# Attention scores of the first half between the sums of the last two token tiles

### What does this kernel compute?

```python
def _L1_xattn_ref(hidden_states, memory_tokens, memory_mask):
    ...
    scores = jnp.einsum('bsd,bmd->bsm', hidden_states, memory_tokens) * scale
    ...
    scores = jnp.where(memory_mask[:, None, :], scores, neg_inf)
    attn = jax.nn.softmax(scores, axis=-1)
    readout = jnp.einsum('bsm,bmd->bsd', attn, memory_tokens)
    ...
    out = jnp.where(valid_b[:, None, None], readout, jnp.zeros_like(readout))
    return out
...
x = x + _L0_xattn_ref(_layernorm(x, axis=-1), itok_BxS_13_99985, ctx_2048, ctx_2048, ctx_2048)
x = x + _L0_ffn_ref(_layernorm(x, axis=-1), ...)
x = x + _L1_xattn_ref(_layernorm(x, axis=-1), ctx_2048, mask_BxS2_bk0)
x = x + _L1_ffn_ref(_layernorm(x, axis=-1), ...)
```

### Which lines change?

The loops over tiles on ScalarE, VectorE and TensorE are written out in another order; no operation is added or left out. On VectorE the second score and the normalization of tile 4 stand between the sums of tiles 6 and 7, and the scores of tiles 2 and 3 right behind the last moments. On TensorE the first half's turns and its first two readouts stand ahead of the turn of the second half's norms. ScalarE's exponentials, copies and normalizations follow that order.

```diff
--- before.py
+++ after.py
@@ -845,32 +845,44 @@
                      .then_inc(diag_done, 1)
             a.activation(warm[:, :], neghalf[:, :], ACT.Exp)
 
+            def exps(t):
+                a.wait_ge(sc_done, t + 1)
+                a.activation(ex[:, t, :], negsc[:, t, :], ACT.Exp, bias=negmax[:, t:t + 1], scale=-1.0,
+                             accum_out=esum[:, t:t + 1]).then_inc(e_done, 1)
+
+            def exps_turned(t):
+                a.wait_ge(eT_done, t + 1)
+                a.activation(exT[:, t, :, :], ps[:, 2 + t % 2, 0:M].rearrange("p (c q) -> p c q", c=FC),
+                             ACT.Copy).then_inc(eT_copied, 1)
+
             norm_odd(2, 0)
             norm_odd(2, 1)
             turned_whole(2, 0)
-            for i in range(NT + 2):
-                if i < NT:
-                    a.wait_ge(sc_done, i + 1)
-                    a.activation(ex[:, i, :], negsc[:, i, :], ACT.Exp, bias=negmax[:, i:i + 1], scale=-1.0,
-                                 accum_out=esum[:, i:i + 1]).then_inc(e_done, 1)
-                if i == 0:
-                    norm_odd(2, 2)
-                    norm_odd(2, 3)
-                if i >= 1 and i - 1 < NT:
-                    t = i - 1
-                    a.wait_ge(eT_done, t + 1)
-                    a.activation(exT[:, t, :, :], ps[:, 2 + t % 2, 0:M].rearrange("p (c q) -> p c q", c=FC),
-                                 ACT.Copy).then_inc(eT_copied, 1)
-                if i == 1:
-                    turned_whole(2, 1)
-                if i == 3:
-
-                    round_gate_up(1, 0, 0, False)
-
-                if i in (5, 7, 9):
-                    norm_odd(3, (i - 5) // 2)
-                if i == 8:
-                    turned_both(3, 0)
+            exps(0)
+            norm_odd(2, 2)
+            exps_turned(0)
+            exps(1)
+            exps_turned(1)
+            exps(2)
+            exps(3)
+            norm_odd(2, 3)
+            exps_turned(2)
+            turned_whole(2, 1)
+            exps_turned(3)
+            round_gate_up(1, 0, 0, False)
+            exps(4)
+            exps(5)
+            exps_turned(4)
+            norm_odd(3, 0)
+            exps(6)
+            exps_turned(5)
+            norm_odd(3, 1)
+            exps(7)
+            exps_turned(6)
+            exps_turned(7)
+            turned_both(3, 0)
+            norm_odd(3, 2)
+
             def logits_out(h):
 
                 r = slice(TH * h, TH * h + TH)
@@ -1318,13 +1330,21 @@
                 if p == 0:
                     v.wait_ge(w_pick_done, 2)
                     v.wait_ge(x_shared, NP)
-                for t in (2 * p, 2 * p + 1):
-                    v.wait_ge(y_loaded[t], 16)
-                    for k in range(KD):
-                        if k:
-                            v.wait_ge(y_part, KD * t + k)
-                        v.scalar_tensor_tensor(x[:, t, :], y_in[:, t, k, :], w_pick[:, t, k:k + 1], x[:, t, :],
-                                               ALU.mult, ALU.add).then_inc(y_part, 1)
+                combine_tile(2 * p)
+                combine_tile(2 * p + 1)
+                combine_end(p)
+
+            def combine_tile(t):
+
+                v.wait_ge(y_loaded[t], 16)
+                for k in range(KD):
+                    if k:
+                        v.wait_ge(y_part, KD * t + k)
+                    v.scalar_tensor_tensor(x[:, t, :], y_in[:, t, k, :], w_pick[:, t, k:k + 1], x[:, t, :],
+                                           ALU.mult, ALU.add).then_inc(y_part, 1)
+
+            def combine_end(p):
+
                 v.wait_ge(y_part, 2 * KD * p + 2 * KD)
                 v.wait_ge(y_sum, p + 1)
                 v.tensor_tensor(x[:, 2 * p:2 * p + 2, :], x[:, 2 * p:2 * p + 2, :],
@@ -1339,41 +1359,59 @@
             combine(2)
             moments(2, 2)
 
-            for i in range(NT + 4):
-                if i < NT:
-                    b = i // 2
-                    v.wait_ge(s_done, i + 1)
-                    v.tensor_tensor_reduce(out=negsc[:, i, :], in0=ps[:, i % 2, 0:M], in1=mask_big[:, b, :],
-                                           scale=-float(D) ** -0.5, scalar=3e38, op0=ALU.add, op1=ALU.min,
-                                           accum_out=negmax[:, i:i + 1]).then_inc(sc_done, 1)
-                if i == 0:
-                    combine(3)
-                    moments(2, 3)
-                    norm_even(2, 2)
-                if i == 1:
-                    norm_even(2, 3)
-                if i == 4:
-                    rest_gate_up(1, 0, 0)
-                if i >= 3 and i - 3 < NT:
-                    t = i - 3
-                    p = t // 2
-                    if t % 2 == 0:
-
-                        v.wait_ge(e_done, t + 2)
-                        v.reciprocal(erec[:, t:t + 2], esum[:, t:t + 2]).then_inc(rec_done, 1)
-                        v.wait_ge(rec_done, p + 1)
-                        v.tensor_scalar(escale[:, t:t + 2], erec[:, t:t + 2], valid[:, p:p + 1], None,
-                                        ALU.mult).then_inc(escale_done, 1)
-                        v.wait_ge(escale_done, p + 1)
-                    v.wait_ge(pv_done, t + 1)
-                    v.scalar_tensor_tensor(x[:, t, :], y_bank(t % 2, t // TH)[:, 0:D], escale[:, t:t + 1], x[:, t, :],
-                                           ALU.mult, ALU.add).then_inc(x_new[3], 1)
-                    if t % 2 == 1:
-                        moments(3, p)
-                if i in (5, 7, 9):
-                    norm_even(3, (i - 5) // 2)
-                if i == 9:
-                    turned_lo(3, 0)
+            def neg_scores(t):
+
+                v.wait_ge(s_done, t + 1)
+                v.tensor_tensor_reduce(out=negsc[:, t, :], in0=ps[:, t % 2, 0:M], in1=mask_big[:, t // 2, :],
+                                       scale=-float(D) ** -0.5, scalar=3e38, op0=ALU.add, op1=ALU.min,
+                                       accum_out=negmax[:, t:t + 1]).then_inc(sc_done, 1)
+
+            def add_read(t):
+
+                p = t // 2
+                if t % 2 == 0:
+                    v.wait_ge(e_done, t + 2)
+                    v.reciprocal(erec[:, t:t + 2], esum[:, t:t + 2]).then_inc(rec_done, 1)
+                    v.wait_ge(rec_done, p + 1)
+                    v.tensor_scalar(escale[:, t:t + 2], erec[:, t:t + 2], valid[:, p:p + 1], None,
+                                    ALU.mult).then_inc(escale_done, 1)
+                    v.wait_ge(escale_done, p + 1)
+                v.wait_ge(pv_done, t + 1)
+                v.scalar_tensor_tensor(x[:, t, :], y_bank(t % 2, t // TH)[:, 0:D], escale[:, t:t + 1], x[:, t, :],
+                                       ALU.mult, ALU.add).then_inc(x_new[3], 1)
+
+
+            neg_scores(0)
+            combine_tile(6)
+            neg_scores(1)
+            norm_even(2, 2)
+            combine_tile(7)
+            combine_end(3)
+            moments(2, 3)
+            neg_scores(2)
+            neg_scores(3)
+            norm_even(2, 3)
+            add_read(0)
+            add_read(1)
+            moments(3, 0)
+            neg_scores(4)
+            rest_gate_up(1, 0, 0)
+            add_read(2)
+            neg_scores(5)
+            norm_even(3, 0)
+            add_read(3)
+            moments(3, 1)
+            neg_scores(6)
+            norm_even(3, 1)
+            neg_scores(7)
+            add_read(4)
+            add_read(5)
+            moments(3, 2)
+            add_read(6)
+            norm_even(3, 2)
+            turned_lo(3, 0)
+            add_read(7)
+            moments(3, 3)
 
             def route1(h):
 
@@ -1875,17 +1913,27 @@
 
             score(0)
             score(1)
-            for t in range(2, NT + 3):
+            score(2)
+            turn_exp(0)
+            score(3)
+            readout(0)
+            turn_exp(1)
+            readout(1)
+            turn_exp(2)
+            turn_exp(3)
+            turn_norm(2, 1)
+            readout(2)
+            readout(3)
+            score(4)
+            score(5)
+            for t in range(6, NT + 3):
                 if t < NT:
                     score(t)
-                if t - 2 < NT and t >= 2:
+                if t - 2 < NT:
                     turn_exp(t - 2)
-                if t == 2:
-                    turn_norm(2, 1)
-                if t >= 3:
+                if t - 3 >= TH:
                     readout(t - 3)
                 if t == NT:
-
                     turn_norm(3, 0)
 
             logits1(0)
```

### What does the profiler show before the change?

How to read it: one execution, slowest core, us unless ns; L and a number is a source line. 1 busy time by engine, 2 the same in 40 slices (tenths; PEclk the granted TensorE clock), 3 DMA queues, 4 the chain that set the end, 5 groups by cost and what they waited for, 6 DMA issues and landing times.

```text
span 369.4 us, 6411 instructions
## 1 busy us (share of the span) xinstructions
PE 320.4 (87%) x1658; PEld 258.3 (70%) x1658; DVE 250.7 (68%) x804; ACT 166.6 (45%) x426; POOL 171.1 (46%) x205
## 2 busy tenths in 40 slices
PE   6898988889998999999699999988599695999910
PEld 5686767777777888888588687876488563887700
DVE  4899885679645665565378877738858687676615
ACT  3645445463055666666344333552167611565300
POOL 4355763200277656537777665703203105746530
PEclk9999999899699999999999999999989969999985
DMA  7998001089948322213322224789791101312247
GB/s 236 410 426 338 4 2 58 0 291 328 285 136 271 98 76 87 84 45 99 103 100 102 86 87 149 255 325 410 259 308 62 58 0 59 112 62 85 77 151 257
DMA packets 24530, 58.92 MB, mean 159 GB/s; under 512 B 3120, under 2 KB 16560, under 8 KB 23216
## 3 DMA queue, kind: packets, MB, share of 16 engines
q1 hardware_dynamic: 18352, 41.73, 31.7%
q0 software_dynamic: 6144, 16.79, 13.5%
HBM read 38.58 MB, written 11.53 MB: 136 GB/s over the span
## 4 chain that ended last, share of the span: by engine, by line
PE 57%; DVE 18%; POOL 6%; DMA 6%; ACT 5%; issue 5%; ACTq 1%; DVEq 0%; POOLq 0%; SPq 0%
PE ps L1773 22%; PE ps L1788 10%; PE ps L1764 4%; DMA y_in<-ye_dram 3%; PE ps L1781 3%; POOL ye_dram L620 2%; PE ps L1519 2%; PE ps L1520 2%; PE ps L1521 2%; PE ps L1739 2%; POOL act_lo L591 2%; PE ps L1853 2%; PE ps L1634 2%; DVE stats L916 2%; PE ps L1550 2%
## 5 line engine op out<-in xcount | busy, mean ns | idle before, releaser
L1773 PE MATMUL ps<-wx,xs 128*128 x408 | 107.3, 386 | 3.6 <-ACT xs L801 2.2
L613 POOL DMA_INDIRECT xg<-hn_dram,row_from x64 | 61.2, 956 | 71.2 <-DVE row_from L1134 26.1
L1773 PEld LDWEIGHTS ps<-wx,xs 128*128 128x128 f32 x408 | 73.1, 192 | 13.8 <-issue 6.5
L620 POOL DMA_INDIRECT ye_dram<-y_pack,row_to x64 | 62.9, 982 | 39.0 <-DVE y_pack L1267 27.1
L1788 PE MATMUL ps<-wx,actT_e 128*128 x204 | 62.0, 386 | 0.0
L1246 DVE COPY actT_e<-ps 128x128 f32<-128x128 f32 x102 | 29.6, 290 | 43.3 <-PE ps L1781 42.5
L1267 DVE SCALAR_TENSOR_TENSOR y_pack<-ps,in_item,y_pack 128x256 f32 x102 | 49.2, 483 | 12.9 <-issue 7.7
L801 ACT ACTIVATE xs<-xgT 128x256 f32 x102 | 42.2, 414 | 13.7 <-issue 3.9
L793 ACT ACTIVATE xgT<-ps 128x256 f32<-128x256 f32 x64 | 24.5, 383 | 48.3 <-PE ps L1764 47.8
L809 ACT ACTIVATE sil_e<-ps 128x128 f32<-128x128 f32 x102 | 28.2, 276 | 37.6 <-PE ps L1773 37.5
L1788 PEld LDWEIGHTS ps<-wx,actT_e 128*128 128x128 f32 x204 | 30.7, 191 | 8.0 <-issue 0.7
(11 more groups left out here) (223 smaller groups left out, 562.2 us busy)
## 6 DMA issues: line engine op xcount, KB each, us to landing
wx<-wx_dram SPq DMA_DIRECT2D x10, 1536.0 KB, 12.9
y_in<-ye_dram SPq DMA_DIRECT2D x8, 768.0 KB, 9.0
y_pack<-zeros SPq DMA_DIRECT2D x1, 3584.0 KB, 15.4
hn_dram<-hn SPq DMA_DIRECT2D x4, 512.0 KB, 2.6
y_pack<-zeros SPq DMA_DIRECT2D x1, 2048.0 KB, 13.6
y_in<-ye_dram SPq DMA_DIRECT2D x4, 512.0 KB, 5.4
y_pack<-zeros SPq DMA_DIRECT2D x1, 1536.0 KB, 7.2
w_raw<-w_dram SPq DMA_DIRECT2D x3, 384.0 KB, 8.2
```

The lines of the kernel that those rows point to most:

```text
L613: pool.indirect_dma_start(out=xg[:, n % NG, :], out_offset=None, in_=hn_dram, in_offset=bass.IndirectOffsetOnAxis(ap=g.row_from[:, c:c + 1 ...
L620: pool.indirect_dma_start(out=g.rows, out_offset=bass.IndirectOffsetOnAxis(ap=g.row_to[:, c:c + 1], axis=0), in_=g.y_pack[:, D * c:D * c + ...
L1773: mm = pe.matmul(ps[:, 2 + n % 2, 0:2 * P], xs[:, n % 2, P * c:P * c + P], g.wx[:, bass.ds(at + 2 * P * c, 2 * P)], start=(c == 0), stop=( ...
```

### How long did it take before?

| What | Value |
|---|---|
| Time, median of 3 runs | 370.39 us (369.17 to 371.28) |
| Profiled execution, its own time | 371.24 us |
| Span in the profile | 369.4 us |
| TensorE matmuls busy | 320.4 us (87%) |
| VectorE busy | 250.7 us (68%) |
| ScalarE busy | 166.6 us (45%) |
| GpSimd busy | 171.1 us (46%) |
| Chain that ended last | PE 57%, DVE 18%, POOL 6%, DMA 6%, ACT 5%, issue 5% |

### What was expected?

VectorE and TensorE were taken to limit in turns; 3.9 us moved out of TensorE's full stretch, less 0.8, about 1 and about 1 us, left about 1.1 us off 370.39 us: 369.3 us, range 367.4 to 371.2.

### Did it help?

Run time went down by 0.63%.

The changed kernel takes 368.7 us (median of 22 runs, 366.22 to 373.6); the kernel before, also 22 runs, takes 371.25 us (three runs had put it at 370.39 us). The ratio is 0.9937, with a 95% interval of 0.9916 to 0.9958, so the change made it about 0.6% faster. The profiled execution has a span of 367.2 us against 369.4 us.

What follows compares the result with a forecast made beforehand.

Steps and rivals of the forecast that it cites:

- TensorE as the limit from 268 us on: TensorE has no free moment from 268 to 283 us; moving work ahead takes about 3.9 us out of that stretch.
- The deductions: Losses in the stage set against the 3.9 us: 0.8 us, about 1 us and about 1 us, leaving about 1.1 us.
- later moments: A score (0.42 us) and a normalization (0.41 us) on VectorE ahead of the last moments delay them some 0.8 us.
- ScalarE's new order: Two exponentials before the last odd normalization, and the turned half before the fourth readout's copy, cost about 1 us.
- VectorE's waits: VectorE, the limit after score 4 with about 12 us of operations, loses about 1 us to waits.
- The score of tile 4: On TensorE behind the fourth readout, claimed at about 272.7 us, no earlier than before.
- The rival: TensorE idles in more places, its clock halves for most of 268 to 283 us: about 372.4 us; slower by over 0.5%: 0.12.
- What follows the stage: Routing, placing and experts behind the last moments: a chain claimed to move along with their end, about 1.1 us sooner.

### Why the time came near the forecast, but not for the forecast reason

The main cause of the gain is TensorE's clock. Before, TensorE stood for 3.57 us until the second half's norms arrived, turned the first of them in 0.63 us at the full clock, and then ran at a granted clock of 0.50 from 268 to 271 us, where a score took 1.91 us instead of 1.03 us and the other norm turns were slow as well. In the changed kernel attention work of the first half stands in that wait, TensorE never waits longer than 0.56 us from 262 to 270 us, and the clock is 1.00 throughout. With the old order kept and only 14 unused matmuls put into the wait, the stage from the moments of tiles 4 and 5 to the last moments shrank from 26.83 to 25.51 us; the change brings it to 24.89 us. So 1.32 of the 1.94 us are the clock alone, about two thirds, and the new order is worth the other 0.62 us at the same clock. These are figures of one profiled execution of each kernel. The whole times bear out the clock's part: with the 14 unused matmuls the ratio to the kernel before is 0.9951 (0.9923 to 0.9979), with the change 0.9937 (0.9916 to 0.9958). They don't show the order's own part, as the two intervals overlap.

The Trainium skill puts it this way in "TensorE: Matmul & The Clock Gate", part 1, under "What's actually happening": "the default state is throttled, and activity releases the throttle." The traces agree with it: unused matmuls in the wait were enough to hold the clock at 1.00 from 268 to 271 us.

**TensorE as the limit from 268 us on.** The forecast read that stretch as full of work, because TensorE was busy for 15.00 of 15 us, and took out 3.9 us of work at its fast durations. This step failed: 3 us of those 15 ran at half clock, and a busy engine at half clock is not an engine with that much work. The mean of 0.89 stood in the same row and was used only for the risk. The 3.9 us were too many even at the full clock: one score, two readouts and three turns moved, and a score at 274.09 us, a turn at 274.95 us, a readout at 275.17 us and the next score at 276.04 us in the trace of before show them following each other 0.86, 0.22 and 0.87 us apart, which makes about 3.3 us. The 1.03 us taken for each includes its overlap with the next.

**The deductions.** Of the 3.9 us, 2.8 were to go to later moments (0.8), to ScalarE's new order (about 1) and to VectorE's waits (about 1), which left 1.1 us as the gain. The later moments came nearly as forecast: from the moments of tiles 4 and 5 to those of tiles 6 and 7 it now takes 6.74 us (260.05 to 266.79 us) against 6.08 us (260.16 to 266.24 us), 0.66 us more. The other two were not measured one by one. Their result is: at an equal clock the new order with all its costs brings 0.62 us, not 1.1 us. The term that was left out, 1.32 us, is larger than the gain forecast, and so the stage gained 1.94 us and the kernel 0.6%. That is the case to which the forecast had given 0.25, faster by over 0.5%, though the interval reaches down to 0.42%. That 368.7 us lies only 0.6 us below the 369.3 us forecast is in part luck: the forecast took 1.1 us off the 370.39 us of three runs, and 22 runs put the kernel before at 371.25 us. The gain itself, 2.3 us by the ratio, is about twice the one forecast.

**The score of tile 4.** The forecast had it no earlier than before, at about 272.7 us, behind the fourth readout, which waits for ScalarE to copy the whole turned half first. The chain of waits of the changed kernel (start us, us, what) shows that order:

```profile
269.63 1.08 ACT hT L679 x2
270.72 0.29 ACT exT L855
...
271.05 1.13 PE ps L1910 x4
...
272.18 0.88 PE ps L1891 x4
```

It begins at 272.18 us, and the negation of its score at 273.08 us, as good as before, when it was 273.21 us by this row of VectorE's timeline:

```profile
273.21 0.42 DVE L1346 CUSTOM_DVE_ANT_0 negsc<-ps,mask_big 128x256 f32<-128x256 f32 x1 [0.31 <-PE ps L1853]
```

The gain lies behind it: from there to the end of the last moments it takes 11.86 us instead of 13.78 us, because the first half's turns and readouts are out of the way, and VectorE with its waits for GpSimd (0.81 and 0.19 us) sets the pace, as forecast. VectorE still stands 2.63 us for that score, so the new order isn't tight either. That the gain shows only there doesn't speak against the clock. With the old order and 14 unused matmuls in the wait, that negation came 11.72 us after the begin of the stage, against 13.05 us before and 13.03 us with the change, and the rest took 13.79 us. So at the same clock the new order costs 1.31 us ahead of this negation and saves 1.93 us behind it, which leaves the 0.62 us. What the full clock gives ahead of it is used up by the costs of the new order.

**The rival.** The strongest way to slower was that TensorE would stand in more places and its clock would fall for most of the stage. The mechanism exists, but the forecast had its sign wrong for this change: it was the kernel before that paid for it. The changed order is near that edge, though. With only its first two readouts put back behind the norm turns, TensorE stood for 3.03 us, the clock was 0.50 from 268 to 274 us, and the stage of the profiled execution took 28.58 us, longer than before the change; with the same two readouts done at both places it took 25.88 us.

**What follows the stage.** The forecast had it move along. It did: 82.26 us against 82.41 us.

Open is how long the clock stays low from one execution to the next. With the two readouts put back the kernel as a whole is not slower than before, ratio 0.9993 (0.9961 to 1.0026), although the stage of its profiled execution is 1.75 us longer. That execution took 373.8 us, the longest of ten with a median of 370.9 us; the profiled one with the readouts at both places took 368.59 us, the shortest of ten with a median of 369.09 us. The medians differ by 1.81 us where the two stages differ by 2.70 us, so the stage of 28.58 us is likely not the usual one; a single profile can't tell.

### What carries over to other kernels?

A busy share of 100% on TensorE is to be read together with the granted clock of the same stretch; where it is under 1.00, look for the wait in front of it, and price that wait with the slow durations behind it. When useful work can be moved into such a wait, its worth is what it takes off the full stretch, less what the new order costs elsewhere (0.62 us net here), and the clock that it holds up (1.32 us); a run with unused matmuls in the wait, sized by their spacing in a trace, tells the two apart before anything is reordered. Moving only a part, so that a wait of some 3 us is left elsewhere, can lose all that the move brings: with two readouts put back the ratio was 0.9993.

### What was not expected of the hardware?

The low clock began at another point and lasted differently long with waits of similar length. In the kernel before TensorE stood for 3.57 us, worked again from 266.68 us, kept a granted clock of 1.00 until about 267.9 us and then had 0.50 until about 271.3 us. With the two readouts put back it stood for 3.03 us until 268.60 us; the clock fell at about 267.9 us, while it still stood, and stayed at 0.50 until about 274.8 us, although TensorE was busy for 3.70 of the 3.70 us from 271.0 to 274.7 us. A matmul of 128 x 128 in fp32 is two records and takes 0.22 us in sequence, so 30 of them lasted 6.86 us.
